# Shared units dealt evenly over the routed steps, the fold inside them, the second norm on ScalarE, and three changes in the first stage

## What was changed

Six things: `units_before` deals 6/5 units per step instead of 29/20; the fold runs in steps 40 to 48, one head pair at a time, with its own buffers, and the projection weights are loaded into `kvp`'s place at step 5 and overwritten pair by pair; wq is loaded when all gate units are through, and its bias and scaling come behind the last step; the second norm is an ACT instruction instead of a DVE one, and its transposes move; the cast of an expert goes out every three tiles; keys of tiles 0 and 1 come ahead of the values' bias, and K'V is closed in 21 operations.

```diff
-FOLD_AT = 73
+FOLD_AT = 40
 def units_before(s):
-    return min(12 * NG, 3 + (s * 29 + 19) // 20)
+    return min(12 * NG, 3 + (s * 6) // 5)
 def walk_m(unit, step, fold):
...
             unit(*order[n])
             n += 1
-        if s >= FOLD_AT:
-            fold(s - FOLD_AT)
+            if n == units_before(s) and FOLD_AT <= s < FOLD_AT + 9:
+                fold(s - FOLD_AT)
         step(s)
     step(NJ)
-    for k in range(NJ - FOLD_AT, 9):
-        fold(k)
...
-    kvT = dgC
-    pjW = region(86, 102).alloc("pjW", [128, NCH * D], BF16)
-    wq_b = region(118, 134).alloc("wq_b", [128, NCH * D], BF16)
+    kvT = [Z.alloc(f"kvT{i}", [128, 128], BF16) for i in range(2)]
     kvp = region(70, 86).alloc("kvp", [128, NCH * D], BF16)
+    wq_b = region(86, 102).alloc("wq_b", [128, NCH * D], BF16)
@@ pe_program, first stage
-        t.wait_ge(s_wv, 16)
-        wide8(2, lambda c: b1bc.ap()[:, c * 128:(c + 1) * 128], wv3).then_inc(s_bias, 1)
...
+        keys(0)
+        tr(1)
+        keys(1)
+        t.wait_ge(s_wv, 16)
+        wide8(2, lambda c: b1bc.ap()[:, c * 128:(c + 1) * 128], wv3).then_inc(s_bias, 1)
+        for i in range(NA):
+            if i >= 2:
+                keys(i)
+            if i and i + 1 < NA:
                 tr(i + 1)
@@ pe_program, expert stage: r_down, m_step, m_fold
+            if FOLD_AT < s + 1 < FOLD_AT + 9:
+                t.wait_ge(c_kvpe, s + 1 - FOLD_AT)
...
+                if FOLD_AT <= s < FOLD_AT + 8:
+                    t.wait_ge(c_kve, s - FOLD_AT + 1)
...
+            s = FOLD_AT + k
+            if k < 8:
+                if k == 0:
+                    t.wait_ge(s_pj, 16)
+                t.wait_ge(r_he, s - 1)
+                t.transpose(pbf(1)[:, 512:640], kvblk.ap()[:, k * 128:(k + 1) * 128],
+                            ident).then_inc(c_kvt, 1)
+            if k:
+                t.wait_ge(c_kve, k)
+                t.wait_ge(r_ye, s - 1)
+                for h in range(2):
+                    last = t.matmul(pf(4 + h), kvT[(k - 1) % 2].ap(),
+                                    pj3[:, k - 1, h * 512:(h + 1) * 512], start=True, stop=True)
+                last.then_inc(c_kvp, 1)
+        def q_bias():
+            t.wait_ge(s_wq, 16)
+            t.wait_ge(c_b1, 1)
+            t.wait_ge(c_t, NO)
+            for o in range(NCH):
+                last = mm8(pf(6)[:, o:o + 1], lambda c: wq3[:, c, o * 128:(o + 1) * 128],
+                           lambda c: b1b.ap()[:, c:c + 1])
+            last.then_inc(c_bq, 1)
+            t.wait_ge(s_wqg, 1)
@@ pe_program, attention stage
-                if g and o in (1, 3, 5):
-                    t2(4 * (g - 1) + 1 + o // 2)
+                if g and o in (1, 3):
+                    t2(4 * (g - 1) + 2 + o // 2)
...
-            t2(4 * g)
+                if k >= 2:
+                    t2(i - 2)
@@ dve_program: K'V closed
-        for pr in range(8):
-            b0 = (pr % 3) * 130
-            own.mark(v.tensor_copy(ksum.ap()[:, pr:pr + 1], pf(5 + pr // 3)[:, b0 + 128:b0 + 129]))
+        for b in range(3):
+            n = 3 if b < 2 else 2
+            acc3 = pf(5 + b)[:, 0:n * 130].rearrange("p (a t) -> p a t", t=130)
+            own.mark(v.tensor_copy(ksum.ap()[:, 3 * b:3 * b + n], acc3[:, :, 128:129]))
...
-                last = v.tensor_copy(ksmat.ap()[rows, pr * 18 + hh:pr * 18 + hh + 1],
-                                     ksum.ap()[rows, pr:pr + 1])
+        for hh in range(2):
+            rows = slice(hh * 64, hh * 64 + 64)
+            last = v.tensor_copy(ksmat.ap()[rows, hh:hh + 127:18], ksum.ap()[rows, :])
@@ dve_program: second norm
+            own.then(v.bn_aggr(mv, st))
+            v.tensor_scalar(nbB.ap()[:, i % 2:i % 2 + 1], mv[:, 0:1], -1.0, None,
+                            op0=ALU.mult).then_inc(b_mv, 1)
-            v.tensor_scalar(h2B[i % 4].ap(), y1, mv[:, 0:1], rsB.ap()[:, i % 2:i % 2 + 1],
-                            op0=ALU.subtract, op1=ALU.mult).then_inc(b_h2, 1)
@@ act_program: second norm
-            s.activation(rs, rs, AF.Exp, scale=-0.5).then_inc(b_rs, 1)
+            own.then(s.activation(rs, rs, AF.Exp, scale=-0.5))
+            own.then(s.activation(nb, nbB.ap()[:, j:j + 1], AF.Identity, scale=rs))
+            if i >= 4:
+                s.wait_ge(b_t, i - 3)
+            s.activation(h2B[i % 4].ap(), y1B[j].ap(), AF.Identity, scale=rs,
+                         bias=nb).then_inc(b_h2, 1)
@@ pool_program
-            g.wait_ge(a_nm, 2 + (5 * e) // 2)
+            g.wait_ge(a_nm, 3 + 3 * e)
...
-            if s == FOLD_AT:
-                g.wait_ge(c_g, 64)
-                g.dma_start(out=_t3(pjW.ap(), D), in_=kc(projT)).then_inc(s_pj, 16)
-                g.wait_ge(c_u, 64)
-                g.dma_start(out=_t3(wq_b.ap(), D), in_=kc(wqT)).then_inc(s_wq, 16)
+            if s == 5:
+                g.dma_start(out=_t3(kvp.ap(), D), in_=kc(projT)).then_inc(s_pj, 16)
+        g.wait_ge(c_g, 64)
+        g.dma_start(out=_t3(wq_b.ap(), D), in_=kc(wqT)).then_inc(s_wq, 16)
```

More of the change, by code:

```diff
@@ L228, in build_core @@
     mvB = Z.alloc("mvB", [128, 4], F32)
+    nbB = Z.alloc("nbB", [128, 4], F32)
     rsB = Z.alloc("rsB", [128, 2], F32)
@@ L249, in build_core @@
     fc2q = [region(lo, lo + 16).alloc(f"fc2q{i}", [128, 8 * D], BF16)
-            for i, lo in enumerate((86, 118, 70, 102))]
+            for i, lo in enumerate((118, 86, 70, 102))]
     stack = contextlib.ExitStack()
@@ L465, in acc, with keys @@
             last.then_inc(a_acc, 1)
-        for i in range(NA):
+        def keys(i):
             t.wait_ge(a_ev, i + 1)
@@ L477, in pe_program @@
             wide8(0, lambda c: xnT_a(i, c), wk3).then_inc(a_k, 1)
-            if i + 1 < NA:
+        keys(0)
[7 more added lines that the diff above has]
+            if i and i + 1 < NA:
                 tr(i + 1)
@@ L506, in pe_program @@
         wsg3, wsu3, wsd3 = _t3(wsg.ap(), D), _t3(wsu.ap(), D), _t3(wsd.ap(), D)
-        wq3, pj3 = _t3(wq_b.ap(), D), _t3(pjW.ap(), D)
+        wq3, pj3 = _t3(wq_b.ap(), D), _t3(kvp.ap(), D)
         def r_down(s):
@@ L626, in pe_program @@
         walk_m(m_unit, m_step, m_fold)
+        q_bias()
         kvp3 = _t3(kvp.ap(), D)
@@ L685, in pe_program @@
                     last.then_inc(b_p, 1)
-            t2(4 * g)
-        for k in (1, 2, 3):
-            t2(NO - 4 + k)
+                if k >= 2:
+                    t2(i - 2)
+        t2(NO - 2)
+        t2(NO - 1)
         for g in range(NG):
@@ L945, in dve_program, with v_weights @@
         last.then_inc(s_wkg, 1)
[L946 to L950, removed]
-        own.wait()
+        own.wait()
+        def v_weights():
+            v.wait_ge(s_bias, 2)
+            own.mark(v.tensor_copy(bvb.ap(), pf(2, 1024)))
+            for c in range(NCH):
+                last = v.tensor_scalar(wv3[:, c, :], wv3[:, c, :], cc("g1", c), None, op0=ALU.mult)
+            last.then_inc(s_wvg, 1)
+            own.wait()
         for i in range(NA):
@@ L955, in dve_program @@
             u1(i)
+            if i == 1:
+                v_weights()
             if i + 2 < NA:
@@ L1041, in m_unit @@
                 v.tensor_copy(shC[i % 2].ap(), pf(6, 1024)).then_inc(c_t, 1)
[L1043 to L1054, removed]
-        c_diag(0)
-        walk_m(m_unit, m_step, m_fold)
+        c_diag(0)
+        v.tensor_copy(b1b.ap(), cc("b1", 0, 8)).then_inc(c_b1, 1)
+        walk_m(m_unit, m_step, no_fold)
+        v.wait_ge(c_bq, 1)
+        own.then(v.tensor_copy(bq.ap()[:, 0:8], pf(6)[:, 0:8]))
+        own.mark(v.tensor_scalar(bq.ap()[:, 8:16], bq.ap()[:, 0:8], 1.0, None, op0=ALU.add))
+        wq3 = _t3(wq_b.ap(), D)
+        for c in range(NCH):
+            last = v.tensor_scalar(wq3[:, c, :], wq3[:, c, :], cc("g1", c), None, op0=ALU.mult)
+        last.then_inc(s_wqg, 1)
         def q_fin(g, o):
@@ L1125, in dve_program @@
                         zsplit(g)
[L1126 to L1129, removed]
+                    if o < 7:
+                        q_fin(g + 1, o)
+                if 2 <= o < 7:
                     fnorm(g, o - 2)
-            fnorm(g, 6)
-            fnorm(g, 7)
+            for c in (5, 6, 7):
+                fnorm(g, c)
+                if c == 6 and not last:
+                    q_fin(g + 1, 7)
             for k in range(4):
                 ln2(4 * g + k)
-                if k:
-                    ln2_norm(4 * g + k - 1)
-        ln2_norm(NO - 1)
         for n in range(NO):
@@ L1268, in m_fold @@
         def m_fold(k):
[L1269 to L1276, removed]
+            if k < 8:
+                s.wait_ge(c_kvt, k + 1)
+                if k >= 2:
+                    s.wait_ge(c_kvp, k - 1)
+                s.activation(kvT[k % 2].ap(), pbf(1)[:, 512:640], AF.Copy).then_inc(c_kve, 1)
+            if k:
+                s.wait_ge(c_kvp, k)
+                s.activation(kvp.ap()[:, (k - 1) * D:k * D], pf(4, 1024),
+                             AF.Copy).then_inc(c_kvpe, 1)
         walk_m(m_unit, m_step, m_fold)
```

(25 more changed lines are left out.)

## The computation

```python
xn = layernorm(x)                                  # x (4, 8192, 1024)
# s: linear attention with elu+1 features, then an MLP
h = layer_norm(xn) ; q, k, v = split(h @ qkv_w.T)  # 16 heads of 64
q, k = elu(q) + 1, elu(k) + 1
kv, ksum = einsum('bhnd,bhne->bhde', k, v), sum(k over n)
z = 1 / (q . ksum + 1e-6)
y = xn + (q @ kv) * z @ proj_w.T + proj_b
s = y + gelu(layer_norm(y) @ fc1_w.T + fc1_b) @ fc2_w.T + fc2_b      # hidden 4096
# g: 2 shared experts of 512, 16 routed experts of 256, top 2 by softmax
shared = (silu(xn @ wg_s) * (xn @ wu_s)) @ wd_s
routed = sum over the top 2 of weight * (silu(xn @ wg_r) * (xn @ wu_r)) @ wd_r
out = x + s * silu(shared + routed)
```

## Where the time went without the edit

| what | value |
|---|---|
| median of 3 runs | 2663.28 us (2661.84 to 2666.25) |
| profiled execution | 2662.54 us, its span 2660.7 us (core 6; cores 2637.6 to 2660.7) |
| busy share PE, DVE, ACT, POOL | 88%, 41%, 30%, 18% |
| granted clock of TensorE, mean of a core | 0.955 to 0.960 |
| first unit of the expert stage in the chain of waits | at 612.5 us |
| first query matmul (L421, attention stage) | at 1370.1 us |
| first fc1 matmul (L702) | at 1769.7 us |
| TensorE waits for wk_b, wv_b at the start | 10.2 and 7.7 us |
| TensorE waits for ksmat (L980) between first and expert stage | 7.5 us |
| TensorE waits for wq_b's load | 24.9 us, once |
| TensorE waits in attention stage for fq, fqn, h2T | 18.3, 16.1 and 14.8 us |
| busy share of the DMA engines from 60 to 300 us | 0.97 to 0.99 |
| the same from 700 to 1200 us | 0.71 |

### Its profile

How to read it: one execution, slowest core, us unless ns; L and a number is a source line. 1 busy time by engine, 2 the same in 40 slices (tenths; PEclk the granted TensorE clock), 3 DMA queues, 4 the chain that set the end, 5 groups by cost and what they waited for, 6 DMA issues and landing times.

```text
span 2660.7 us, 36033 instructions; the slowest of 8 cores (2637.6 to 2660.7 us)
## 1 busy us (share of the span) xinstructions
PE 2346.7 (88%) x12122; PEld 1108.2 (42%) x12359; DVE 1104.1 (41%) x1754; ACT 806.6 (30%) x1384; POOL 466.8 (18%) x394
## 2 busy tenths in 40 slices
PE   4899989998988999896368888779999999999998
PEld 1454544554444444442223333334444444444444
DVE  3555468874322333222127777732240322403224
ACT  1455444552222222221133353432313223132230
POOL 0000000002333333233112434430010100101000
PEclk9999899999999999998689998879999999999999
DMA  8999865335866777578872333382231322313212
GB/s 146 153 179 180 147 127 110 82 64 171 270 215 237 252 261 249 211 236 262 203 187 58 95 96 96 95 170 74 77 111 48 127 72 71 118 41 127 77 66 80
DMA packets 97842, 375.41 MB, mean 141 GB/s; under 512 B 11968, under 2 KB 11968, under 8 KB 83968
## 3 DMA queue, kind: packets, MB, share of 16 engines
q0 software_dynamic: 37472, 218.42, 33.9%
q1 hardware_dynamic: 60192, 154.67, 17.5%
HBM read 359.71 MB, written 95.16 MB: 171 GB/s over the span
## 4 chain that ended last, share of the span: by engine, by line
PE 71%; DMA 12%; DVE 7%; issue 5%; ACT 3%; POOL 1%; DVEq 0%; ACTq 0%; POOLq 0%; SPq 0%
PE ps L702 17%; PE ps L717 17%; PE ps L421 10%; PE ps L433 9%; PE ps L544 4%; PE ps L588 4%; DMA xA<-x 4%; PE ps L682 3%; DMA xsR<-xn_dr,tidS 3%; DMA xn_dr<-xtok 3%; PE ps L426 3%; PE ps L515 2%; ACT h2T L1293 2%; DMA wv_b<-wvT 2%; DMA wq_b<-wqT 1%
## 5 line engine op out<-in xcount | busy, mean ns | idle before, releaser
L702 PE MATMUL ps<-h2T,xnT 128*128 128x512 bf16 x2007 | 442.8, 380 | 5.6 <-ACT h2T L1293 3.2
L717 PE MATMUL ps<-fc2q,gel 128*128 128x512 bf16 x2007 | 441.0, 379 | 2.2
L702 PEld LDWEIGHTS ps<-h2T,xnT 128*128 128x128 bf16 x2048 | 200.8, 98 | 246.2 <-issue 5.9
L717 PEld LDWEIGHTS ps<-fc2q,gel 128*128 128x128 bf16 x2048 | 200.4, 98 | 241.6
L1340 ACT ACTIVATE gel<-ps,cf_s 128x512 bf16<-128x512 f32 x256 | 175.8, 687 | 310.7 <-PE ps L702 309.6
L1151 DVE SCALAR_TENSOR_TENSOR tD<-sD,tD 128x1024 f32<-128x1024 f32 x32 | 39.2, 1226 | 415.5 <-ACT sD L1345 415.5
L1465 POOL DMA_INDIRECT ygD<-ys_dr,posi x64 | 68.8, 1074 | 809.4 <-DVE tD L1147 713.0
L1374 POOL DMA_INDIRECT wt<-wt_dr,widx x79 | 74.3, 940 | 485.0 <-PE ps L515 445.7
L544 PE MATMUL ps<-wt,xsT 128*128 128x512 bf16 x612 | 154.6, 396 | 2.9 <-DMA wt<-wt_dr,widx 1.1
L682 PE MATMUL ps<-kvp,fqn 128*128 128x512 bf16 x500 | 128.1, 417 | 22.1 <-DVE y1B L1097 20.5
L421 PE MATMUL ps<-xnT,wq_b 128*128 128x512 bf16 x497 | 128.0, 407 | 21.3 <-DVE fq L1066 18.1
(11 more groups left out here) (183 smaller groups left out, 3039.6 us busy)
## 6 DMA issues: line engine op xcount, KB each, us to landing
xA<-x SPq DMA_DIRECT2D x64, 512.0 KB, 9.9
wt_dr<-wr POOLq DMA_DIRECT2D x16, 1536.0 KB, 21.2
ys_dr<-ysR SPq DMA_DIRECT2D x79, 256.0 KB
xD<-x SPq DMA_DIRECT2D x32, 512.0 KB
out<-xD SPq DMA_DIRECT2D x32, 512.0 KB, 2.6
xn_dr<-xtok SPq DMA_DIRECT2D x32, 256.0 KB, 21.3
sh_dr<-shC SPq DMA_DIRECT2D x32, 256.0 KB
xnB<-xn_dr SPq DMA_DIRECT2D x32, 256.0 KB, 3.9
```

What stands on the lines that cost most here:

```text
L702: last = t.matmul(pf(o % 4), fc13[:, c, o * 128:(o + 1) * 128], _t3(h2T.ap(), 512)[:, c, :], start=c == 0, stop=c == NCH - 1)
L717: last = t.matmul(pf(bank + h), gel.ap()[:, o * 512 + k * 128: o * 512 + (k + 1) * 128], fc2q[o // 8].ap()[:, (o % 8) * 1024 + h * 512: (o ...
```

## On the chip

New time over old: 0.9641, so faster.

| | before | after |
|---|---|---|
| median of 10 runs each, side by side | 2662.93 us | 2567.82 us |
| ratio after to before, 95% interval | | 0.9641 (0.962 to 0.9663) |
| profiled execution, spans of its cores | 2637.6 to 2660.7 us | 2542.3 to 2561.8 us |
| granted clock of TensorE, mean of a core | 0.955 to 0.960 | 0.966 to 0.974 |

A forecast was written before the change was run, and what follows sets the result against it. The prediction took TensorE, busy 88% of the span, to bound the kernel outside its waits, and counted fillable idle time: -68 expert, -21 and -3 first, -30 attention, last unchanged. Sum -122 us, giving 2541 us, range 2500 to 2590.

The forecast's parts named there:

- Expert stage, forecast -68 us: Expert stage: even dealing removes 88 us of idle time, less about 12 us for wqT and 8 us for denser gathers.
- the waits for tokens would go with the routed-only stretch: End of expert stage, 1200 to 1370 us: most of 60.9 us of gathered-token waits lie there; its 88 us should go.
- the load of projT: End of expert stage before the change: loads of projT and wqT were said to stop TensorE once more; no separate size.
- The tail that wqT's late load leaves: Behind the last expert step: wqT still lands late, with eight scalings on VectorE behind it; cost about 12 us.
- First stage, forecast -24 us: First stage: slower casts and earlier keys give -21 us, closing K'V in 21 operations gives -3 us.
- The slower casts: First stage: a cast per three tiles thins transfers where queues are full, cutting xtok waits; 15 us gain.
- Keys of two tiles ahead of the values: First stage: keys of two tiles placed ahead of wv; 6 us gain.
- Closing K'V: End of first stage: closing K'V in 21 operations; 3 us gain.
- Attention stage, forecast -30 us: Attention stage: the second norm leaves VectorE, on which TensorE mostly waits, for ScalarE, which has room; 30 us gain.
- I take half of the 60 us: Attention stage: the norm's 32 operations of 1.86 us, about 60 us, leave VectorE; half counted as gain, 30 us.
- Last stage, forecast 0: Last stage, the second stage of matmuls: its 891 us were said to stay.
- The other side: Transfers bind even expert steps; ScalarE delays attention 1.5 us for each of 32 tiles; near 2680 us; slower given 0.02.

## Looking back

### Why the prediction was right in its range and its main cause, and wrong about the attention stage

The main cause of the 95 us is the even dealing of the shared units over the 79 routed steps. With the dealing put back, and the fold ten steps earlier, the ratio to the kernel before was 0.9889 instead of 0.9641, some 66 us (2641.3 us instead of 2567.8). Not all of that is the dealing's: six of the eight cores of that run had a low granted clock, 0.80 or 0.81, for the first 200 us of the expert stage, which a run with even dealing showed as well. On the two others the expert stage took 55 and 61 us more, 751.5 and 757.4 us, as much as the whole gain of that stage, 753.2 to 696.1 us. So the earlier fold and the later load of wq, which that run keeps, gave next to nothing by themselves. The forecast was 2541 us in 2500 to 2590; measured were 2567.8.

One thing stands in no term of the forecast, which counts idle time alone: with less idle time TensorE was granted a higher clock, 0.966 to 0.974 of full speed in place of 0.955 to 0.960, and its matmuls took 29 us less. In the emptiest 40 us of the hole before, from 1280 to 1320 us, the granted clock was 0.59.

**Expert stage, forecast -68 us, measured -57 us.** The direction and the place were right. In this stage 13 of the 57 us are faster matmuls (625 to 612 us busy). Wrong was the claim that the waits for tokens would go with the routed-only stretch: on the slowest cores they fell only from 60.9 to 45.3 us, as the median of the eight cores from 52.0 to 43.3 us, and lie spread over the whole stage. What went instead were the wait for wq's load (24.9 us to 4.7, with 4.8 for its scaling; as medians 30.1 to 8.9), and 13.2 and 12.5 us of waits for rbC and shC, which units standing back to back had caused and which came back with the old dealing; against them stand 6.1 us more for midC. The forecast had none of the waits for rbC, shC and midC in its sum. The forecast also names the load of projT as a stop before the change; the trace before has no wait of TensorE for it. The remaining token waits are mostly order of issue: with each token gather moved ahead of the weights' gather and its wait, they fell to 6.3 us on the slowest core and the stage to 673.0 us, while 15.8 us of waits for weights appeared; the kernel took 2561.0 us, which its interval does not tell from 2567.8. The Trainium skill, in DMA: Bandwidth & Descriptors, section "Two DMAs through the same engine are not ordered", says that descriptors of one queue of one engine start in order; a small gather behind a 1.5 MB one fits that, but no run here tells the place in the queue from the later issue. The tail that wqT's late load leaves, forecast at about 12 us, grew by 9.6 us: from the last routed matmul to the first query matmul it was 6.5 us before and is 16.1 us after (medians).

**First stage, forecast -24 us, measured -9.7 us.** This is the term that was mis-sized most, in four parts. The slower casts: forecast 15 us. TensorE's waits for xtok did fall by 15.4 us on the slowest cores (42.5 to 27.1), but with the old pace put back the stage ended only 6.7 us later, and 3.4 to 6.1 us of these waits came back; what took the others away was not tried. The later start, next, can be a part of it, as it leaves the tiles more time to come. Keys of two tiles ahead of the values: forecast 6 us of gain; measured by the first K'V matmul, which came at 66.3 us before and at 70.1 after, 3.8 us of loss. Before, VectorE scaled wk while TensorE waited 7.7 us for wv's load, and wv beside the first keys; after, that load is no wait any more, but TensorE waits 4.6 us for the scaling of wk and, once more, 4.6 us for that of wv, which nothing hides. That is read from the two traces; the order was not put back in a run. And the 256 small matmuls of the routing logits took 12.6 us instead of 9.1, for a stop in the midst of them that no engine explains; with the old pace they took 9.9 us. Closing K'V gave 1.1 us of the 3 forecast (7.7 to 6.6 us from the last K'V matmul to the first gate matmul).

**Attention stage, forecast -30 us, measured -33 us, for another reason.** That the two numbers are close is luck. The step that failed is "I take half of the 60 us" of the norm that leaves VectorE. The medians of the eight cores, in us; the columns behind the second are TensorE's waits:

| | stage | matmuls busy | y1B | fqn | fq | h2T | h2B | z |
|---|---|---|---|---|---|---|---|---|
| before | 389.9 | 308.4 | 20.6 | 16.1 | 19.4 | 17.9 | 0.0 | 7.7 |
| after | 357.0 | 296.8 | 0.5 | 8.0 | 24.1 | 22.0 | 0.0 | 3.9 |
| after, norm on VectorE again | 359.2 | 292.8 | 0.3 | 8.0 | 17.6 | 6.4 | 24.8 | 7.7 |
| after, transposes at their old places | 363.7 | 299.9 | 0.5 | 7.7 | 24.0 | 22.0 | 0.0 | 8.0 |
| after, VectorE's old order | 372.9 | 303.8 | 0.5 | 16.2 | 24.7 | 22.0 | 0.0 | 4.0 |

With only the norm put back on VectorE the stage grew by 2.2 us, not by 30. VectorE's load did fall with the change (220.2 us busy in 362, before 263.7 in 370), but in the new order of the stage TensorE waits for the norm's results at the transposes whichever engine makes them. The largest single part is order: with VectorE's last query operation back ahead of the last normalisers, 15.9 us were lost; with the transposes back behind the projections, 6.7 us. The three single losses add up to 24.8 us of 33; they interact, and which part is shared was not tried. The largest wait that went, 20 us for y1B, came back in none of the three. So what took it away is not shown: the norm's leaving and the new places of the transposes may each be enough. No run has the norm on VectorE together with the transposes at their old places, and what the norm's move would be worth there stays open.

**Last stage, forecast 0, measured +1.2 us.** The forecast held.

**The other side**, that every step becomes bound by transfers, did not come about: the DMA engines were busy for 0.80 of the time from 700 to 900 us, and TensorE 184.6 of these 200 us. Nor did ScalarE, now in the chain of the second norm, hold back the attention stage by 1.5 us for each tile: TensorE's waits for h2T grew from 17.9 to 22.0 us in the whole stage.

### What to carry to other kernels

Work that needs no transfers was worth most here where it covered every transfer-bound step alike. Deal it out so that it ends with the last of them, and count as gain also the waits of its own chains that vanish when its pieces no longer stand side by side. Taking work off a busy engine need not shorten a stage: put the one operation back, and if the time stays, look at the order of the few operations on which the bottleneck waits. When several things changed at once, taking back one at a time can miss what two of them do together. Issue the small transfer that is needed first ahead of the large one and ahead of its wait.

### What the runs showed of the hardware that was not expected

- The same norm of 128x1024 fp32 took 0.80 to 3.46 us on VectorE (median 1.86), while on ScalarE all 32 took 1.24 us:

```profile
L1319 ACT ACTIVATE h2B<-y1B,nbB,rsB x32: 1243/1244/1245, 1356.9 to 1659.9; 128x1024 bf16<-128x1024 f32 x32
```

  Beside the norm on VectorE, in the trace before, GpSimd's additions of 2.1 to 2.6 us run back to back. The Trainium skill, in SBUF — State Buffer, section "Who interferes with whom", says that VectorE in a two-port mode, which a tensor_scalar can take, and GpSimd lock each other out for a whole instruction; the spread agrees, no run here took GpSimd away.
- A steady granted clock between the two levels of 1.2 and 2.4 GHz: 0.81 of full speed, about 1.94 GHz, while TensorE was busy all of the time, in the run with the old dealing, core 0 (columns as in the windows above):

```profile
700.00:720.00 20.00, 20.00 (x93) 9.08 (x92) 6.57 (x17) 5.20 (x8) 4.98 (x6) 0.81 0.69 220
```

  It ended by 800 us (0.99 from 800 to 820 us). Eight gate matmuls of a routed step took 2.10 us in it and 1.73 us right after. Six of the eight cores had it in this run, and six in the run with the old cast pace, none in the other profiled executions. After the change all eight cores ran from 1700 to 2500 us, dense matmuls throughout, at 1.00, so the cause stays open.
- A stop of 7.6 us inside 256 matmuls of 16 columns, with nothing to wait for in the profile, on core 1 after the change, and 4.8 to 8.4 us over all eight cores. Before the change it was 0 to 4.7 us, and 0 to 5.5 us in the changed kernel with the old cast pace; in the five other runs, which keep the slower casts, 3.7 to 9.1 us. So it goes with the pace of the casts; why is not shown.
